# A decoder block in which each engine gets its own written order of steps, with a new prologue and the cosine polynomial of all four pairs on VectorE

### What does this kernel compute?

```python
x = x + attn_block(layernorm(x))                   # 8 batches x 128 tokens x 128
x = x + xattn(layernorm(x), ctx, ctx, mask)        # masked softmax attention on the context
x = x + ffn(layernorm(x), gate_w, w1, w2)          # 16 experts, top 1, capacity 80, dff 512
...
# attn_block: 8 heads of 16
Q, K, V = x@Wq + bq, x@Wk + bk, x@Wv + bv
qq, kq = Q@Wc2q + bc2q, K@Wc2q + bc2q              # 8 numbers per head
fid = (qq . kq) / max(|qq| |kq|, 1e-8)
qw = fid * (1 + 0.1 * sin(pi * fid))
probs = softmax(0.5 * qw + 0.5 * (Q . K) / sqrt(16))
x1 = layernorm(x + (probs@V)@Wo + bo) * g1 + beta1
qm = (x1@W1 + b1)@Wm + bm                          # 8 numbers per token
qe = tanh(qm) * cos(qm * pi / 4)
out = layernorm(x1 + (qe@Wqo + bqo)@W2 + b2) * g2 + beta2
...
# ffn: tokens go to their best expert while it has room, others get 0
h = gelu(dispatch(tokens)@w1); out = combine(h@w2) * gate_probability
```

### Which lines change?

The slot table goes. On each of TensorE, ScalarE, VectorE and GpSimd the steps become functions, and a written list of calls gives each engine an order of its own. The polynomial of the cosine runs on VectorE for all four pairs (before: GpSimd for three). In the prologue, fills move ahead of the first load's arrival, the bias of the unit queries and keys enters as a matmul with a row of ones, and ScalarE takes the squares from PSUM. The fold matmuls come behind the first cosines, and the transposed context is made in the cosine stage. The bias matmuls of the projections are replaced by biases in ScalarE copies. Three banks instead of four hold the scores. A routed row now carries the residual too (258 numbers instead of 130), so the last scatter writes instead of adding. 34 matmuls of 512 columns in BF16 replace 22 of 128 columns in FP32 as fillers before the experts.

```diff
-ROW = D + 2
+ROW = 2 * D + 2
...
+                sp.dma_start(xd[:, e:e + 4, 0:D + 2],
+                             toks[e * CAP:(e + 4) * CAP, 0:D + 2].rearrange("(e c) r -> c e r", e=4)).then_inc(s[f"back{e // 4}"], 16)
+            for h, back in enumerate(("back_res0", "back_res1")):
+                es = slice(h * NE // 2, (h + 1) * NE // 2)
+                sp.dma_start(xd[:, es, D + 2:ROW],
+                             toks[es.start * CAP:es.stop * CAP, D + 2:ROW].rearrange("(e c) r -> c e r", c=CAP)).then_inc(s[back], 16)
...
-                if p == NPAIR - 1:
-                    link(ones_row)
-                    pool.wait_ge(s["th_sb"], p + 1)
-                    g.tensor_tensor(qe, th, sig[:, pb].unsqueeze(2).broadcast_to([128, PAIR, NQ]), ALU.mult).then_inc(s["ths_sb"], 1)
-                    return
...
+            rstd_1(0); scaled_tanh(0); rstd_1(1); scaled_tanh(1); rstd_2(0); rstd_2(1); rstd_3(0); rstd_1(2); scaled_tanh(2)
+            rstd_3(1); rstd_2(2); rstd_4(0); rstd_3(2); rstd_1(3); scaled_tanh(3); rstd_4(1); rstd_2(3); rstd_3(3); scatter(0)
+            rstd_4(2); scatter(1); rstd_4(3); scatter(2); scatter(3)
...
-                                     eo[:, e, :], None, bounds_check=TOK - 1, oob_is_err=False,
-                                     compute_op=ALU.add).then_inc(s["routed"], 16)
+                                     eo[:, e, :], None, bounds_check=TOK - 1, oob_is_err=False).then_inc(s["routed"], 16)
...
+                act.wait_ge(s["qk_ps"], h + 1)
+                a.activation(sq[:, h * HALF:(h + 1) * HALF, :], quads(4 + h), ACT.Square).then_inc(s["sq_sb"], 1)
...
+            turned_maxima(1); exponential(0); exponential(1); exponential(2); exponential(3); exponential(4); exponential(5)
+            mixed_copy(0); exponential(6); exponential(7); att_copy(0); squares_1(0); tanh_of(0); mixed_copy(1); turned_maxima(2)
+            qe_copy(0); att_copy(1); exponential(8); exponential(9); squares_1(1); exponential(10); exponential(11); tanh_of(1)
+            mixed_copy(2); squares_2(0); qe_copy(1); squares_2(1); turned_maxima(3); att_copy(2); x2_copy(0); squares_1(2)
+            logits_scaled(0); tanh_of(2); exponential(12); logits_exp(0); exponential(13); x2_copy(1); weights_copy(0)
+            logits_scaled(1); exponential(14); exponential(15); qe_copy(2); logits_exp(1); mixed_copy(3); squares_2(2); x3_copy(0)
+            residual_copy(0); att_copy(3); weights_copy(1); squares_1(3); gate_exp(0); x2_copy(2); tanh_of(3); logits_scaled(2)
+            x3_copy(1); residual_copy(1); qe_copy(3); logits_exp(2); squares_2(3); weights_copy(2); x2_copy(3); logits_scaled(3)
+            x3_copy(2); logits_exp(3); weights_copy(3); gate_exp(1); residual_copy(2); x3_copy(3); gate_exp(2); gate_exp(3)
+            residual_copy(3)
...
-                dve.wait_ge(s["qk_ps"], h + 1)
-                v.tensor_tensor(qk[:, hb, :], quads(4 + h), bqkr.unsqueeze(1).broadcast_to([128, HALF, 128]),
-                                ALU.add).then_inc(s["qk_sb"], 1)
-                dve.wait_ge(s["qk_sb"], h + 1)
-                last = v.tensor_tensor(sq[:, hb, :], qk[:, hb, :], qk[:, hb, :], ALU.mult)
+                dve.wait_ge(s["sq_sb"], h + 1)
+                last = v.tensor_reduce(t0[:, hb, :], sq[:, hb, :].rearrange("p b (n q) -> p b n q", q=NQ), X, ALU.add)
             link(last)
...
-            def last_cosine(p):
+            def qm_of(p):
+                dve.wait_ge(s["rstd1"], p + 1)
+                for n, b in enumerate(of_pair(p)):
+                    last = v.scalar_tensor_tensor(ffs[:, 0, b, :], yq[:, n, D:RIN], rstd[:, 1, b:b + 1], fbm[:, 1, :],
+                                                  ALU.mult, ALU.add)
+                last.then_inc(s["qm_sb"], 1)
+
+            def cosine_of(p):
...
-                dve.wait_ge(s["ths_sb"], 1)
+                dve.wait_ge(s["ths_sb"], DVE_COSINES.index(p) + 1)
+                if p:
+                    dve.wait_ge(s["qe_sb"], p)
                 v.scalar_tensor_tensor(qe9[:, pb, 0:NQ], acc7, COS[0], ths, ALU.add, ALU.mult).then_inc(s["qe_sb"], 1)
...
+            arg(0); arg(1); arg(2); arg(3); arg(4); arg(5); maximum(8); arg(6); arg(7); divide(0); maximum(9); maximum(10)
+            qm_of(0); maximum(11); cosine_of(0); divide(1); arg(8); arg(9); arg(10); arg(11); maximum(12); qm_of(1); maximum(13)
+            cosine_of(1); maximum(14); gained_out(0); divide(2); maximum(15); x2_of(0); gained_out(1); stats_3(0); x2_of(1)
+            stats_3(1); arg(12); arg(13); qm_of(2); masked_maxima(0); arg(14); cosine_of(2); arg(15); masked_maxima(1)
+            recip_sums(0); x3_of(0); recip_sums(1); stats_4(0); gained_out(2); divide(3); x2_of(2); route(0); stats_3(2)
+            payload(0); counted(0); x3_of(1); gate_weight(0); qm_of(3); slots_of(0); cosine_of(3); masked_maxima(2); stats_4(1)
+            route(1); gained_out(3); recip_sums(2); counted(1); x2_of(3); stats_3(3); x3_of(2); payload(1); masked_maxima(3)
+            route(2); recip_sums(3); slots_of(1); x3_of(3); slots_of(2); counted(2); route(3); slots_of(3); stats_4(2); payload(2)
+            gate_weight(1); gate_weight(2); stats_4(3); payload(3); gate_weight(3)
...
-                v.tensor_scalar(eo[:, e, :], ps[EO_BANK[e % 3]][0:CAP, 0:128], xd[:, e, D:D + 1], None,
-                                ALU.mult).then_inc(s["eo_sb"], 1)
+                v.scalar_tensor_tensor(eo[:, e, :], ps[EO_BANK[e % 3]][0:CAP, 0:128], xd[:, e, D:D + 1], xd[:, e, D + 2:ROW],
+                                       ALU.mult, ALU.add).then_inc(s["eo_sb"], 1)
...
-            def keep_warm(bank, n):
-
-                for _ in range(n):
...
+            bias_row = bqkr[:].unsqueeze(1).broadcast_to([1, HALF, 128])
+            t.matmul(quads(4), ones1[:], bias_row, start=True, stop=False, skip_group_check=True)
+            pe.wait_ge(s["wqk_sb"], 1)
+            t.matmul(quads(5), ones1[:], bias_row, start=True, stop=False, skip_group_check=True)
...
-            pe.wait_ge(s["fold_sb"], 2)
-            for c in range(4):
-                t.matmul(ps[6][:, 0:NQ], fw1T[:, c, :], fwm[:, c, :], start=(c == 0), stop=(c == 3))
-            for c in range(4):
-                t.matmul(ps[7][0:NQ + 1, 128:256], fwqoT[:, :, c], fw2[:, c, :], start=(c == 0), stop=(c == 3))
-            t.matmul(ps[6][:, 128:256], cen, gcen, start=True, stop=True).then_inc(s["fold_ps"], 1)
...
             cosines(0)
-            pe.wait_ge(s["v_sb"], 2)
...
             maxima(1)
+            cosines(1)
+            pe.wait_ge(s["fold_sb"], 3)
+            t.matmul(ps[6][:, 256:256 + NQ + NE], cen, wg[:], start=True, stop=True)
...
+            cosines(2)
             turn_maxima(0)
-            cosines(2)
-            pe.wait_ge(s["mT_sb"], 1)
-            pe.wait_ge(s["fold_sb"], 6)
+            turn_ctx(0)
+            maxima(4)
+            maxima(5)
+            centre_ctx(0)
+            cosines(3)
+            turn_ctx(1)
+            maxima(6)
...
-                    t.matmul(ps[Y_BANK][:, 0:PAIR * RIN], ones1[:], biasY.rearrange("p b c -> p (b c)"),
-                             start=True, stop=False, skip_group_check=True)
-                    t.matmul(ps[PAIR_BANK[p]][:, 0:PAIR * RA], ones1[:], biasA.rearrange("p b c -> p (b c)"),
-                             start=True, stop=False, skip_group_check=True)
...
+            dots(0); turn_maxima(1); maxima(8); dots(2); mix(0, 0); dots(4); mix(0, 1); dots(6); turn_back(0); project_input(0)
+            turn_att(0); maxima(9); project(0); mix(1, 0); maxima(10); mix(1, 1); maxima(11); turn_maxima(2); turn_back(1)
+            dots(8); turn_qe(0); turn_att(1); project_input(1); dots(10); project(1); maxima(12); feed(0); maxima(13); mix(2, 0)
+            mix(2, 1); maxima(14); turn_back(2); turn_qe(1); maxima(15); feed(1); turn_att(2); turn_maxima(3); turn_x2(0)
+            project_input(2); project(2); dots(12); logits(0); dots(14); turn_x2(1); turn_weights(0); logits(1); mix(3, 0)
+            weigh(0); turn_qe(2); mix(3, 1); feed(2); turn_x3(0); turn_back(3); gate(0); project_input(3); turn_att(3)
+            turn_weights(1); project(3); weigh(1); turn_x2(2); rank(0); logits(2); turn_x3(1); turn_qe(3); gate(1); feed(3)
+            turn_weights(2); weigh(2); rank(1); turn_x2(3); logits(3); turn_x3(2); gate(2); turn_weights(3); weigh(3); rank(2)
+            turn_x3(3); gate(3); rank(3)
+
+            for _ in range(34):
```

More of the change, by code:

```diff
@@ L424, in _ @@
[L424 to L433, removed]
@@ new lines, in scatter @@
+            def scatter(p):
+                pool.wait_ge(s["si_sb"], p + 1)
+                pool.wait_ge(s["w_sb"], p + 1)
+                pool.wait_ge(s["pay_sb"], p + 1)
+                pool.wait_ge(s["pay_res"], p + 1)
+                if p == 0:
+                    pool.wait_ge(s["zrow"], 16)
+                for b in of_pair(p):
+                    g.indirect_dma_start(toks, bass.IndirectOffsetOnAxis(ap=si[:, b:b + 1], axis=0),
```

(123 more changed lines are left out.)

830 lines of the change are left out of this document (341 added, 489 removed).

### Where does the old version spend its time?

One profiled execution on the slowest core, in us unless ns is written; L12 is line 12 of the kernel. 1 busy time (PEld: TensorE's weight loads), 2 busy tenths in 40 slices (PEclk: granted clock), 3 DMA queues, 4 the chain that ended last, 5 costly groups with the idle time before them and its releaser, 6 DMA issues.

```text
span 224.5 us, 2888 instructions
## 1 busy us (share of the span) xinstructions
PE 161.5 (72%) x990; PEld 125.0 (56%) x990; DVE 95.6 (43%) x304; ACT 69.0 (31%) x193; POOL 80.9 (36%) x166
## 2 busy tenths in 40 slices
PE   0679189887798989769909944956445949999930
PEld 0466078555544356537607833854324949999920
DVE  2699941877444252314044261558455100112110
ACT  2115234636232222512434251234142131222200
POOL 4746900070000000632162237612504300578882
PEclk9999857855555555965875595575555875799996
DMA  6518999980000000000000000100101050022121
GB/s 105 129 39 244 335 338 337 338 215 3 6 0 3 0 0 0 3 0 0 0 0 26 0 0 0 49 0 4 47 0 41 16 119 3 4 17 21 16 17 11
DMA packets 18517, 13.94 MB, mean 62 GB/s; under 512 B 6085, under 2 KB 14022, under 8 KB 18500
## 3 DMA queue, kind: packets, MB, share of 16 engines
q1 hardware_dynamic: 16132, 12.79, 20.1%
q0 software_dynamic: 1792, 0.90, 3.3%
q10 hardware_dynamic: 576, 0.04, 0.2%
HBM read 11.63 MB, written 2.38 MB: 62 GB/s over the span
## 4 chain that ended last, share of the span: by engine, by line
PE 53%; DVE 20%; POOL 11%; issue 6%; DMA 5%; ACT 3%; SPq 1%; DVEq 0%; POOLq 0%
PE bank L1326 7%; PE bank L1340 6%; PE bank L1159 5%; PE bank L1065 4%; PE bank L969 2%; PE bank L1174 2%; PE bank L1216 2%; DMA xs<-in_x 2%; POOL out L473 2%; PE bank L1301 2%; PE bank L1211 2%; PE bank L1193 2%; DVE G L735 2%; PE bank L1221 2%; PE bank L1154 2%
## 5 line engine op out<-in xcount | busy, mean ns | idle before, releaser
L473 POOL DMA_INDIRECT out<-md,G x16 | 22.6, 1409 | 20.1 <-DVE md L958 17.0
L1340 PE MATMUL bank<-w2s,G 128*80 128x128 f32 x128 | 24.8, 288 | 0.0
L373 POOL TENSOR_TENSOR rstd<-md,mhalf 128x2 f32<-128x2 f32 x8 | 5.6, 700 | 53.2 <-ACT md L574 53.2
L1326 PE MATMUL bank<-G,w1s 128*128 128x80 f32 x128 | 24.4, 290 | 0.0
L1326 PEld LDWEIGHTS bank<-G,w1s 128*128 128x128 f32 x128 | 22.1, 225 | 0.0
L958 DVE TENSOR_SCALAR md<-bank,G 80x128 f32<-80x128 f32 x16 | 5.6, 347 | 35.2 <-PE bank L1340 32.2
L765 DVE TENSOR_REDUCE md<-bank 128x4 f32<-128x512 f32 x16 | 10.6, 687 | 19.0 <-PE bank L1087 19.0
L1340 PEld LDWEIGHTS bank<-w2s,G 128*80 128x80 f32 x128 | 15.3, 162 | 0.0
L638 ACT ACTIVATE G<-G 128x512 f32<-128x512 f32 x16 | 10.0, 623 | 13.0 <-DVE G L820 13.0
L463 POOL DMA_INDIRECT slot_tokens<-md,si x8 | 8.3, 1038 | 15.3 <-DVE si L941 13.4
L1159 PE MATMUL bank<-md,kT 32*128 32x256 f32 x64 | 13.6, 566 | 0.0
(11 more groups left out here) (268 smaller groups left out, 357.8 us busy)
## 6 DMA issues: line engine op xcount, KB each, us to landing
w1s<-in_L_ffn_w SPq DMA_DIRECT2D x4, 1024.0 KB, 12.4
slot_tokens<-blank SPq DMA_DIRECT2D x1, 650.0 KB, 11.2
G<-slot_tokens SPq DMA_DIRECT2D x4, 162.5 KB, 3.3
xs<-in_x SPq DMA_DIRECT2D x2, 256.0 KB, 3.9
G<-in_L_attn_W SPq DMA_DIRECT2D x2, 256.0 KB
cx<-in_ctx SPq DMA_DIRECT2D x1, 512.0 KB, 4.1
mk<-in_mask_BxSxS_fk SPq DMA_DIRECT2D x1, 512.0 KB, 5.4
out<-xs SPq DMA_DIRECT2D x4, 128.0 KB
```

Source lines behind the costliest of these rows:

```text
L473: g.indirect_dma_start(rows, bass.IndirectOffsetOnAxis(ap=xd[:, e, D + 1:D + 2].bitcast(U32), axis=0), eo[:, e, :], None, bounds_check=TOK ...
L1326: last = t.matmul(ps[5 + e % 3][:, c * CAP:(c + 1) * CAP], w1s[:, e, c * 128:(c + 1) * 128], xdT[:, e * CAP:(e + 1) * CAP], start=True, st ...
L1340: last = t.matmul(ps[EO_BANK[e % 3]][0:CAP, 0:128], hT[:, e % 3, c, :], w2s[:, e, c, :], start=(c == 0), stop=(c == 3))
```

### How fast was the old version?

| what | value |
| --- | --- |
| time, median of 3 runs | 225.01 us (223.28 to 228.63) |
| profiled execution, its time and span | 226.28 us, span 224.5 us |
| busy: PE, DVE, POOL, ACT | 161.5 us, 95.6 us, 80.9 us, 69.0 us |
| chain that ended last | PE 53%, DVE 20%, POOL 11%, issue 6%, DMA 5%, ACT 3% |
| prologue, cosine stage | 0 to 38 us, 38 to 57 us (PE busy 15.25 of 19 us, clock 0.63) |
| slots, way to the experts, experts | 57 to 173 us, 173 to 184 us, 184 to 215 us |
| token scatter (L463), 8 | mean 1038 ns on POOL |
| scatter of results with addition (L473), 16 | mean 1409 ns on POOL |
| last scatter starts | 218.99 us, 3.6 us after the last expert's product was scaled (215.06 + 0.35 us) |
| polynomial on POOL of the first pair | 91.90 to 97.47 us |
| fold matmuls on the chain (L1039, L1041, L1042, L1047) | 1.51, 1.81, 0.73 and 0.88 us |
| fills (L716, L717), bias adds (L722), squarings (L725) on the chain | 0.91 and 0.91; 0.59 and 0.61; 0.69 and 0.70 us |
| bias matmuls (L1211) on the chain | 1.21, 0.91, 0.91 and 0.91 us |
| context transposes and centring on the chain (L969, L1301) | 1.06, 2.07, 1.04 and 2.01 us |

### What did the forecast say?

No single bound: from 57 to 173 us, TensorE at half clock alternates with waits for short dependent steps. 225 - 8 + 6 - 6 - 4 - 10 - 3 - 3 = 197 us, 80% between 188 and 208 us.

### Faster or slower?

Faster: a run takes 13.9% less time than it did.

The changed kernel takes 195.54 us (median of 10 runs, 192.40 to 200.46), the kernel before 226.17 us (median of 10, 223.28 to 228.82). The ratio is 0.861, with a 95% interval of 0.853 to 0.868, formed from the fast runs of both kernels alone; that of the two medians is 0.865. The runs of the changed kernel differ with the clock that TensorE was granted: over all recorded executions the span went from 187.1 us at a mean clock of 0.793 to 198.7 us at 0.746.

A forecast was written before the change was run, and what follows sets the result against it.

The forecast's parts named there:

- 4 for the bias matmuls: Bias matmuls leave the kernel, where they ran at half clock: near 4 us saved.
- The term of 10 us: Around the polynomials and softmax sums: VectorE polynomials and another order fill part of TensorE's waits, together 10 us saved.
- The polynomial on VectorE: Cosine polynomial of the pairs: 2.5 us on VectorE against 5.6 us on GpSimd, where TensorE waited 11.0 us in three places.
- Earlier cosines: Before the cosine stage: fold matmuls move behind first cosines, VectorE does less, about 8 us saved; 6 us given back in stage.
- Moving the context steps: Context transposes go from the attention stage to the cosine stage: part of 6 us given back there, 6 us saved later.
- The experts at full clock: Start of the experts, 184 to 192 us at 0.50 before: a longer run of fillers gives full clock, 3 us saved.
- The tail: Behind the last expert: scatters no longer add, 1.04 us against 1.41, so their queue shrinks, 3 us saved.
- The feared stalls: Fixed engine orders: a step placed too early blocks ready work, 6 us for each of four pairs, ending near 231 us.

### Why the prediction came out right, and which of its terms did not

**The main cause.** Two separate parts of the change carry 23.8 of the 30.6 us between the medians. Of the changed kernel (195.54 us), the version with the slot order put back took 208.41 us, the one with three polynomials back on GpSimd 207.65 us, and the one with both 219.34 us. So the written order, with the score banks that belong to it, is worth 12 to 13 us and the polynomial on VectorE 11 to 12 us, and they nearly add up. What is left, 219.34 against 226.17 us, is 6.8 us (8.6 us against the 227.96 us of the kernel before on the same chip) for the prologue, the bias matmuls, the wide rows and the plain scatters together; their shares were not run apart.

**The score stage bounds the change, as argued.** The prediction held that the middle of the kernel alternates between TensorE at half clock and waits for short steps, and that the gain is there. The score stage, from the first scores to the last rank matmul, went from 115.4 to 74.6 us, more than the whole gain of 32.4 us between the two profiled spans. By terms of the prediction it should have lost only 20 us: 10 for polynomial and order together, 6 for the context, 4 for the bias matmuls. The term of 10 us was the one mis-sized. It counted only part of the idle time: 11.0 us of waits behind the polynomial and 8.0 us behind the softmax sums. Those waits did shrink, to 3.8 and 1.6 us. But with slot order and GpSimd polynomials both put back, the stage took 107.5 us. So the two are worth 32.9 us in it, of which 6.7 us were lost again behind it. The context and the bias matmuls have the other 7.9 us, near their 10.

**What that term missed: idle time first, and a clock.** Between those two kernels (107.5 and 74.6 us) TensorE's idle time in the stage fell from 37.8 to 15.4 us, which is 22.4 of the 32.9 us. The other 10.5 us are shorter busy time of the same 440 or so matmuls (69.7 to 59.2 us), with the granted clock at 0.61 and at 0.75. The clock has two levels, 1.2 and 2.4 GHz, and the mean says how long each was held.

How much of the clock's part belongs to the change is less sure. Of the two parts put back singly, the polynomials on GpSimd made the stage 12.5 us longer, 3.4 us of it idle and 9.1 us the same matmuls at 0.64, and the slots 25.8 us longer, 14.9 us of it idle and 10.9 us busy time at 0.60. But with the slots in place, the GpSimd polynomials added 7.1 us to the stage, all of it idle time, and the clock stayed (0.60 and 0.61). And the version with only the context steps moved back, which took no more time than the changed kernel by the medians, was profiled at 0.64 in that stage with 13.1 us idle. Over whole executions the mean clocks do lie apart: 0.746 to 0.794 in the changed kernel, 0.736 to 0.752 with the GpSimd polynomials, 0.723 to 0.743 with the slots, 0.724 to 0.736 with both, 0.690 to 0.722 before.

Stretches of 10 us show when the clock rises. The changed kernel from 90 to 120 us, then the version with the slots back from 120 to 150 us:

```profile
90.00:100.00 10.00, 7.79 (x69) 5.69 (x69) 8.09 (x34) 3.90 (x16) 4.01 (x11) 0.87 0.00 0
100.00:110.00 10.00, 8.13 (x82) 5.48 (x81) 7.38 (x27) 6.97 (x25) 2.57 (x8) 0.96 0.01 2
110.00:120.00 10.00, 5.89 (x47) 5.06 (x48) 9.09 (x53) 5.05 (x23) 4.58 (x12) 1.00 0.09 28
```

```profile
120.00:130.00 10.00, 6.21 (x24) 4.64 (x24) 7.37 (x40) 3.55 (x17) 3.19 (x5) 0.69 0.12 40
130.00:140.00 10.00, 5.11 (x23) 4.31 (x23) 5.74 (x28) 4.30 (x19) 3.66 (x11) 0.50 0.01 2
140.00:150.00 10.00, 5.68 (x22) 4.41 (x22) 6.01 (x36) 2.13 (x9) 4.70 (x8) 0.50 0.13 41
```

In the first, matmuls come in 7.8 and 8.1 of 10 us and the clock reaches 0.96; it then stays up at 5.9 of 10 us. In the second, TensorE is busy 6.2, 5.1 and 5.7 of 10 us, and the clock goes from 0.69 to 1.2 GHz (0.50). Busy time doesn't explain the level alone, as the kernel before shows at the start of its score stage:

```profile
57.00:67.00 10.00, 9.54 (x44) 5.13 (x46) 4.40 (x8) 2.31 (x6) 0.00 (x0) 0.50 0.01 2
67.00:77.00 10.00, 9.21 (x54) 4.54 (x52) 2.59 (x5) 2.95 (x6) 0.00 (x0) 0.50 0.01 2
```

That the change lengthened the high-clock stretches is what the mean clocks suggest, and it is not shown: the runs did not vary the clock by itself, and between executions of one kernel it varies too. One control is at hand: at a mean clock of 0.746 the changed kernel had a span of 198.7 us and the version with GpSimd polynomials 204.8 us, and at 0.751 and 0.752 they had 196.9 and 204.1 us. So 6 to 7 of those 12 us are there at an equal mean clock.

**The polynomial on VectorE.** The step was right in kind: 5.6 us on GpSimd against 2.5 us on VectorE, a ratio of 2.2. But the two are not the same instructions. GpSimd's version has 21 of them in its 5.6 us, three of which (the scale, the row of ones and the scaled tanh) stay on GpSimd after the change. VectorE's version has 12, most of which do two operations each. From start to end that is 0.27 us for an instruction on GpSimd and 0.21 us on VectorE, a ratio of 1.3: the instructions themselves take 0.18 to 0.30 us with 0.07 us between dependent ones on GpSimd, and 0.17 to 0.19 us with 0.02 us between on VectorE. The Trainium skill (GPSIMD Engine Reference, 3.1 Elementwise — side-by-side cycle accounting) has GpSimd 1.96 times slower for an add of 2048 elements per partition; these steps have 16, and no run here has one of 2048. So fewer instructions are the larger part of the shorter polynomial; form and engine were not run apart. Three polynomials shorter by 3.1 us each are 9.3 us; the runs gave 10.9 and 12.1 us.

**Earlier cosines, by about 8 us: right, and given back.** The first cosine came 10.7 us earlier (37.9 to 27.2 us). The prediction gave back 6 us in the cosine stage; it was 14.8 us (19.4 to 34.2), so the scores began 4.1 us later than before. The 6.5 us by which that stage shrank with the context steps moved out of it again are one part. The fold matmuls are another: they keep TensorE busy 4.5 us in that stage. A third lies at its end, in the chain of the changed kernel:

```profile
57.46 0.70 DVE G L765
58.16 3.23 issue
61.39 0.61 PE bank L1199 x4
```

TensorE stands 3.7 us there with nothing that the profile names, where the wait for `small_known`, the load of its value and the branch stand; before, the wait for VectorE (2.5 us) covered the same place. With the context steps moved out, TensorE's idle time there was 1.9 us and again behind VectorE. What makes up the 3.2 us of the chain was not run apart.

**Moving the context steps, net nothing: right.** The prediction had -6 and +6. With them moved back, the kernel took 195.92 us against 195.54 us.

**The experts at full clock, 3 us: wrong.** The experts took 29.5 us, 1.3 us less than before, with the clock at 0.50 up to 160 us again. The fillers did end before the data came: they run from 136.5 to 146.4 us, and the first transposed rows came at 152.8 us. In the version with the slot order the fillers, 160.4 to 169.9 us, reach to the first transposes at 169.7 us, the clock is 1.00 from 171.8 us, and the experts take 26.7 us. Against 30.8 us before that is 4.1 us, so a gain of that size can be had, and the changed kernel has 2.8 us less of it. But that the fillers reach the data isn't enough: with slots and GpSimd polynomials both put back they ended at 177.9 us, the transposes came at 177.8 us, and the experts took 30.8 us all the same, with the clock at 0.57 from 181.6 to 185 us and at 0.61 from 185 to 190 us. There TensorE was busy only 4.7 of the 6.6 us ahead of the first product, in the version with the slots alone 6.25 of 6.8 us. Whether that gap decides it was not run apart.

**What the prediction did not have: 8.6 us behind the score stage.** The way from the last rank matmul to the first expert grew from 11.9 to 20.5 us. The written list of VectorE has the statistics and payload of the third pair and two gate weights behind the routing of the last pair, so that GpSimd stood idle for 9.17 us and then had six scatters of 1.0 us and two reciprocal roots in a row. With three of those steps placed ahead of that routing in VectorE's list, and nothing else changed but the order of two steps behind it, the way took 15.4 us, and the kernel 192.19 us. The version with the slot order, which keeps the wide rows and the extra loads, has a way of 11.9 us. So the wide rows are not the cause.

**The tail, 3 us: right.** A scatter that adds kept GpSimd for 1.41 us, one that only writes for 0.91 us, and the time from the last scaled product to the end fell from 9.1 to 6.1 us, in the profiles of all versions with plain scatters.

```profile
L469 POOL DMA_INDIRECT out<-md,G x16 | 14.6, 912 | 25.0 <-DVE md L980 18.4
```

**The feared stalls.** The strongest way to be not faster was a step placed too early that blocks its engine, 6 us for each pair. The lists hold no such stall in the score stage: the longest single wait of TensorE in it is 3.0 us behind a polynomial, and the 3.7 us just ahead of it are no wait for a step that the profile names. The one misplaced group stands behind it, too late and not too early, and made up 5.1 of the 8.6 us by the run that moved it.

The total of 197 us was met within 1.5 us by luck, because the errors cancelled. Between the two profiles, the score stage gave 20.8 us more than its terms and the start 2.7 us more, while the cosine stage gave back 8.8 us more, the way to the experts 8.6 us that no term had, and the experts 1.7 us less.

### What carries over to other kernels?

- Where TensorE's mean clock lies between its two levels, a longer wait can come with slower matmuls: a slower polynomial added 3.4 us of idle time and 9.1 us of busy time to one stage of the written order, but 7.1 us of idle time and no busy time to that of the slots. So keep the idle part and the clock part apart, and let the second stand as a range.
- Count all the waits that a new order can fill. The term of 10 us took part of 19 us of named waits; the idle time that order and polynomial removed was 22.4 us.
- A written order per engine wins where a step of one pair can stand in the wait of another (8.0 us behind the softmax sums became 1.6). Each list must be read to its end: here three steps that feed GpSimd's scatters stood behind the last pair's routing, and placing them ahead of it took 5.1 us off the way to the experts.
- Work moved ahead of a stage is paid there. Here a start 10.7 us earlier and a stage 14.8 us longer made the next one begin later.

### What did the hardware show that was not expected?

- The clock differed between executions of one kernel: mean 0.746 to 0.794 for the changed kernel, spans 187.1 to 198.7 us; before, spans from 221.3 us at 0.706 to 227.7 us at 0.691 were seen.
- In the changed kernel TensorE held 2.4 GHz (1.00) from 110 to 120 us while busy 5.9 of 10 us, and from 120 to 130 us the mean clock was 0.56, with 7.3 of 10 us busy. In the kernel before it held 1.2 GHz (0.50) from 57 to 77 us while busy 9.5 and 9.2 of 10 us. Busy time alone doesn't say which level is granted.
- An indirect scatter to memory with addition occupied GpSimd for 1.41 us, one without for 0.91 us, both with 80 rows of 128 numbers.
